# Causal attention stage: small products spread over both units of a batch, and the output's normalisation moved from VectorE to GpSimd

## The chip, the cores and the metric

The kernel runs on one core of a Trainium2 chip. The metric is the device time of one execution in microseconds, the median over the runs. The engines are TensorE (PE in the profile; PEld is its weight loading), VectorE (DVE), ScalarE (ACT), GpSimd (POOL) and SyncE (SP), whose queue issues nearly all DMAs here.

## The reference, cut to what matters

```python
# x: (8, 1024, 256) fp32; 16 heads of width 16
mu, var = mean(x), mean((x - mu) ** 2)                    # over the last axis
xn = (x - mu) / sqrt(var + 1e-6) * ln_g + ln_b
q, k, v = split(xn @ w_qkv.T + b_qkv)                     # each (b, 16, s, 16)
scores = where(causal, q @ k.T / 4, -inf)
probs = softmax(scores / 0.1) * clip(sigmoid(xn @ w_ent.T + b_ent), 0.1, 2.0)   # the gate is per key
attn = ((probs @ v) @ w_out.T + b_out) * 0.1
x = layernorm(x + attn)                                   # eps 1e-5: "the output" of the causal stage
x = layernorm(x + ffn(x))                                 # local and routed attention: not touched
```

## The kernel before, in words

The program has two parts, one behind the other: `causal_attention`, which writes the normalised rows to `x1_scratch` (x_scratch in the profile), and `feed_forward`, which reads them. The second begins when every engine has left the first. Only the first is changed.

The causal stage works on 16 units: batch b, and head group hg of 8 heads, u = 2b + hg. A unit takes 96 beats (n = 0 to 95). All five engines run through the same list of steps and beats, each with its own instructions, and meet through semaphores; each engine's instructions run in program order.

In every beat TensorE makes one tile of scores in the layout query x key (L879, bank `psS[n % 3]`), from which VectorE takes the row maxima (L660 with the causal mask, L663 without), and one tile in the layout key x query (L888, with the mask added by L891 on the diagonal, bank `psT[n % 3]`), which ScalarE turns into exp (L569). The first kind runs 96 - SHIFT beats ahead of the second (`score_at`), so that the maxima are there when they are needed. TensorE can be three beats ahead of VectorE and of ScalarE, as there are three banks for each. Every eighth beat (n % 8 == 6) it makes the value products of two key tiles (L860).

The maxima of half a unit go through a chain of five small VectorE steps (`maxima(uu, half, stage)`: L616 negated maximum, L619 cast, L621 difference, L623 cast, L625 difference), are transposed by TensorE (L803, "m0" and "m1"), copied (`maxima_out`, L631), stored and loaded again by SP (`maxima`, L374 and L377) into the rows of `qs` that the second kind of products reads.

All other products of TensorE are "small": they are written into one bank, `psM`, at fixed beats, the slots, and each waits until the one before it has been emptied (`task_before`). Per batch they are: "xt", four groups of four transposes of the normalised input (L812, emptied by ScalarE, L529); "pj", the query and key projections of a unit (L835), emptied in four steps: ScalarE L538 (bf16 part), VectorE L725 (rest), ScalarE L545 (second part), GpSimd L478 (third part); "v", the value projection (L826, emptied by VectorE L698 or L703); "ot", the transposes of the value products (L817), of which VectorE takes the row sums' reciprocals (L638) and the quotients (L649, into `AO`); "at", the transposes of `AO` (L812, emptied by ScalarE L551 into `AOT`); "y", the output product (L842), with VectorE L740 adding it to `xres`, L745 and L750 taking its moments, GpSimd L484 and L486 making 1/deviation by a power, VectorE L770 normalising, GpSimd L494 multiplying with the two routing tokens and ScalarE L561 summing the products. `xres` is the residual: loaded by SP (L386) at the start of a batch's first unit, and the bias added by one GpSimd instruction (L451).

"ot" number k is head quad k // 2 and token half k % 2; k = 3 belongs to the unit before. "at" number k is column half k // 2 (the head group) and token half k % 2.

The three parts of each projected unit are written to DRAM (`parts_out(half)`, two DMAs of 384 KB, L351 and L352) and read again as stacks, rows regrouped by head (`stacks(half)`, twelve DMAs of 128 KB, L366 and L368). They are for the unit two steps ahead. `parts_out(0)` waits until the stacks of the unit before have been read.

The order is written out by hand in the slot tables. A step that reads a slot has it as `n - offset in SLOT`, so every part of a task follows its slot by a fixed number of beats. Before the first unit there are two steps, (-1, 0) and (-1, 1), that only prepare; behind the last one, step (8, 0) finishes the last batch's output with banks of its own.

## Time and profile before

| | us |
|---|---|
| median of 3 runs | 2582.24 |
| lowest, highest | 2580.3, 2582.35 |
| the profiled execution | 2573.22 |
| its span, first to last instruction | 2571.5 |

The rows below come from that one execution. The first score product of the causal stage starts at 50.8 us, the first full unit at 94.3 us, the last product of the last unit's exp tiles ends at 1366.8 us, and the second part of the program starts at 1393.8 us. "Busy" is the time in which an engine had an instruction running; the matmuls' ends are modelled.

### The profile page before, as it was taken

The page shows a single profiled execution, that of the slowest core. Times are in us where ns is not written, and L with a number is a line of the kernel's source. Part 1 is how long each engine was busy: PE and PEld are TensorE (multiplying, and loading weights), DVE is VectorE, ACT ScalarE, POOL GpSimd, SP SyncE. Part 2 cuts the span into 40 slices and gives each one's busy share as a digit, 9 for nine tenths or more (in the row PEclk, how much of TensorE's full clock was granted, in tenths as well). Part 3 has the DMA queues.
Part 4 walks back from the last instruction along what each step waited for, and adds up shares of the span by engine and source line. Part 5 has one row for each costly group of instructions (what it writes and reads, how often), then busy time and mean ns, then how long its engine had stood idle before and what let it go on. Part 6 is the DMA issues. An engine that isn't in the chain of part 4 may idle for free. (4 is left out here: it accounts for less than half of the span.)

```text
span 2571.5 us, 42696 instructions
## 1 busy us (share of the span) xinstructions
PE 2328.3 (91%) x14763; PEld 1285.7 (50%) x14763; DVE 1836.2 (71%) x5284; ACT 1464.4 (57%) x3272; POOL 639.5 (25%) x559
## 2 busy tenths in 40 slices
PE   5899999999999999999895999999999987999994
PEld 2345444444444444445442566666666654555552
DVE  4878777887878878877763567676667863477676
ACT  2365666666666666666573466666664223565552
POOL 4101212211212112131022122221212135345613
PEclk8899999999999999999997999999999998999997
DMA  7543444425344353434213000000000003333324
GB/s 131 104 76 56 99 78 79 80 52 108 76 76 83 61 109 68 67 74 70 44 35 107 25 17 9 17 9 17 9 17 9 1 11 101 91 84 89 92 55 90
DMA packets 138565, 159.17 MB, mean 62 GB/s; under 512 B 23218, under 2 KB 108637, under 8 KB 138256
## 3 DMA queue, kind: packets, MB, share of 16 engines
q1 hardware_dynamic: 128560, 140.09, 27.2%
q0 software_dynamic: 9216, 14.78, 3.0%
q8 instruction: 119, 1.95, 0.3%
q10 hardware_dynamic: 576, 1.57, 0.2%
q14 instruction: 94, 0.77, 0.1%
HBM read 105.18 MB, written 61.74 MB: 65 GB/s over the span
## 5 line engine op out<-in xcount | busy, mean ns | idle before, releaser
L569 ACT ACTIVATE pf<-psT 128x512 f32<-128x512 f32 (+3 forms) x1536 | 672.4, 497 | 390.2 <-PE psT L891 297.2
L660 DVE CUSTOM_DVE_ANT_0 psS<-psS,mask_qk 128x128 f32<-128x128 f32 (+3 forms) x1024 | 495.4, 500 | 208.6 <-PE psS L879 205.7
L879 PE MATMUL psS<-ks,qs 96*128 96x512 bf16 (+3 forms) x1536 | 504.5, 332 | 33.8 <-DVE m L660 15.6
L888 PE MATMUL psT<-qs,ks 99*128 99x512 bf16 (+3 forms) x1536 | 491.8, 328 | 9.6 <-ACT pf L569 8.1
L663 DVE TENSOR_REDUCE m<-psS 128x1 f32<-128x512 f32 x512 | 350.3, 684 | 48.2 <-PE psS L879 45.5
L860 PE MATMUL psO<-pf,vx 128*32 128x512 f32 (+3 forms) x3072 | 292.9, 499 | 0.0
L879 PEld LDWEIGHTS psS<-ks,qs 96*128 96x128 bf16 x1536 | 150.1, 98 | 266.1 <-issue 93.9
L1428 POOL TENSOR_TENSOR l_pn<-l_pr,l_rs 128x1024 f32<-128x1024 f32 x64 | 121.3, 1896 | 549.3 <-DVE l_rs L1657 549.2
L891 PE MATMUL psT<-mask_kq,ident_b 128*128 128x128 bf16 x1024 | 223.6, 220 | 0.0
L888 PEld LDWEIGHTS psT<-qs,ks 99*128 99x128 bf16 x1536 | 150.7, 98 | 115.6 <-ACT pf L569 68.6
L1395 POOL DMA_INDIRECT chosen_scratch<-h_xb,rowT x128 | 128.5, 1004 | 120.2 <-DVE h_xb L1833 74.6
L860 PEld LDWEIGHTS psO<-pf,vx 128*32 128x32 f32 x3072 | 80.7, 110 | 135.0 <-issue 78.7
L660 DVE DVE_READ_ACCUMULATOR2_ANT m<- 128x1 f32 x1024 | 144.1, 141 | 0.0
L835 PE MATMUL psM<-xnT,wqk 128*128 128x512 f32 x244 | 131.9, 626 | 10.6 <-DVE rest L725 10.6
L1849 DVE TENSOR_REDUCE h_nm<-h_psS 128x1 f32<-128x512 f32 x128 | 82.3, 684 | 75.0 <-PE h_psS L2108 75.0
L1502 ACT ACTIVATE l_pT<-l_psP 128x512 f32<-128x512 f32 x128 | 69.5, 595 | 114.9 <-PE l_psP L1997 113.7
L891 PEld LDWEIGHTS psT<-mask_kq,ident_b 128*128 128x128 bf16 x1024 | 101.1, 99 | 62.8 <-issue 1.8
L2040 PE MATMUL l_psYZ<-l_wo,l_aT 128*128 128x256 f32 x512 | 126.0, 390 | 4.7 <-DVE l_aT L1790 4.2
L1645 DVE TENSOR_REDUCE l_nmax<-l_psS 128x8 f32<-128x1024 f32 x64 | 78.3, 1223 | 65.7 <-PE l_psS L1964 65.7
L1952 PE MATMUL l_psX<-l_xhT,l_wq 128*128 128x512 f32 x256 | 122.2, 612 | 3.0 <-DVE l_xhT L1641 3.0
L1952 PE MATMUL l_psX<-l_xhT,l_wkv 128*128 128x512 f32 x256 | 123.1, 605 | 0.0
L2040 PEld LDWEIGHTS l_psYZ<-l_wo,l_aT 128*128 128x128 f32 x512 | 97.8, 194 | 49.8 <-issue 21.5
(281 smaller groups left out, 4080.6 us busy)
## 6 DMA issues: line engine op xcount, KB each, us to landing
qs<-part_scratch SPq DMA_DIRECT2D x192, 128.0 KB, 6.2
ks<-part_scratch SPq DMA_DIRECT2D x192, 128.0 KB, 6.7
part_scratch<-qp SPq DMA_DIRECT2D x32, 384.0 KB, 2.6
part_scratch<-kp SPq DMA_DIRECT2D x32, 384.0 KB, 3.4
xin<-in_L_attn_x_dram SPq DMA_DIRECT2D x8, 1024.0 KB, 12.5
xres<-in_L_attn_x_dram SPq DMA_DIRECT2D x8, 1024.0 KB, 15.3
x_scratch<-xn SPq DMA_DIRECT2D x32, 256.0 KB, 2.1
l_xu<-x_scratch SPq DMA_DIRECT2D x16, 512.0 KB, 3.9
```

The costliest lines, as they stand in the source:

```text
L569: act.activation(pf[:, m % RING, h, 0:w], psT[:, n % 3, 0:w], ACT.Exp, scale=SCALE).then_inc(ex, 1)
L660: v.tensor_tensor_reduce(out=psS[:, ns % 3, 0:w], in0=psS[:, ns % 3, 0:w], in1=mask_qk[:, 512 - w:512], scale=1.0, scalar=-3e38, op0=ALU.a ...
L663: v.tensor_reduce(m2[:, i, j, c:c + 1], psS[:, ns % 3, 0:w], AX.X, ALU.max).then_inc(mx, 1)
L835: last = pe.matmul(to, wqk[:, part, col:col + P], xnT[:, part, 512 * half:512 * half + 512], start=part == 0, stop=part == 1)
L860: last = pe.matmul(psO[VP * h:VP * h + VP, a - 512 * c:512], vx[g][:, j, 4 * qd + h, :], pf[:, pm % RING, h, 0:w], start=j == 0, stop=j == ...
L879: pe.matmul(psS[:, ns % 3, 0:w], qs[g1][0:QK_ROWS, i, P * j:P * j + P], ks[g1][0:QK_ROWS, i, a:a + w], start=True, stop=True).then_inc(sc, 1)
L888: last = pe.matmul(psT[:, n % 3, 0:w], ks[hg][:, i, P * j:P * j + P], qs[hg][:, i, a:a + w], start=True, stop=not diag)
L891: last = pe.matmul(psT[:, n % 3, 0:P], ident_b[:], mask_kq[:], start=False, stop=True)
L1395: pool.indirect_dma_start(out=chosen[b][:, :], out_offset=bass.IndirectOffsetOnAxis(ap=rowT[:, at:at + 1], axis=0), in_=xb[b % 2][:, c, :] ...
L1428: pool.tensor_tensor(pn[:], l_pr[:], l_rs[:, 1, :].unsqueeze(2).to_broadcast([P, FH, P]), ALU.mult).then_inc(s_n, 1)
L1952: last = pe.matmul(out, lhs, rhs, start=kt == 0, stop=kt == KT - 1)
L2040: last = pe.matmul(psY, l_aT[:, ft, :], lw_o[:, ft, :], start=ft == 0, stop=ft == FT - 1)
```

## The change

1. SHIFT goes from 32 to 28, and all slots are set anew: the four "pj" of the first unit move from its first half to its second, "y" from the second half to the middle, and "at" is split over both units of a batch: k = 0 at beat 2 of the second unit, k = 1 at its beat 88, k = 2 and 3 at beats 2 and 27 of the next first unit. (`at_no` numbers them.)
2. The maxima's chain runs in three beats, one step, two steps, two steps, in place of five beats; it starts one beat later behind its half of the scores for m1.
3. The first unit's stacks are loaded together with the other half at the end of the unit, as its parts are ready only then. In the step before everything the load of the second batch's x is issued behind the stacks' load, and not at its head.
4. The output's normalisation, two instructions a chunk of 256 tokens, is done by GpSimd right behind its power, in the beat Y_SLOT + 6, and not by VectorE in the beat Y_SLOT + 7.

```diff
--- before.py
+++ after.py
@@ -211,18 +211,19 @@
         CHUNK_ENDS = (3, NCH - 1)
         ITEMS = NQD * NCH
 
-        SHIFT = 32
-        M1_SLOT = 37
-        XT_SLOT = (9, 12, 15, 18)
-        PJ_SLOT = {0: (23, 28, 33, 39), 1: (9, 15, 20, 26)}
-        AT_SLOT = (48, 51, 55, 58)
-        Y_SLOT = (66, 71, 76, 81)
-        V_SLOT = (40, 44, 49, 55, 65, 71, 76, 81)
-        GATE_SLOT, VX0_SLOT, VX1_SLOT = 58, 66, 10
-        OT_SLOT = {0: {45: 3, 61: 0, 89: 1, 92: 2}, 1: {32: 3, 58: 0, 61: 1, 84: 2}}
-        M0_SLOT = {0: 87, 1: 87}
-        M0_CHAIN, M1_CHAIN = BEATS // 2 + 1 + SHIFT, SHIFT
-        PARTS_OUT = {0: (35, 45), 1: (22, 33)}
+        SHIFT = 28
+        M1_SLOT = 33
+        XT_SLOT = (6, 15, 19, 23)
+        PJ_SLOT = {0: (65, 70, 79, 87), 1: (6, 15, 20, 25)}
+        AT_SLOT = {0: {2: 2, 27: 3}, 1: {2: 0, 88: 1}}
+        Y_SLOT = (37, 46, 51, 56)
+        V_SLOT = (29, 37, 41, 46, 55, 64, 69, 78)
+        GATE_SLOT, VX0_SLOT, VX1_SLOT = 49, 53, 10
+        OT_SLOT = {0: {10: 3, 42: 0, 61: 1, 75: 2}, 1: {11: 3, 51: 0, 60: 1, 74: 2}}
+        M0_SLOT = {0: 83, 1: 83}
+        M0_CHAIN, M1_CHAIN = BEATS // 2 + 1 + SHIFT, SHIFT + 1
+        CHAIN = {0: (0,), 1: (1, 2), 2: (3, 4)}
+        PARTS_OUT = {0: (78, 95), 1: (23, 36)}
         STAT_SLOT, NORM_SLOT = 62, 78
         TWO_PART = ("v", "pj", "y")
 
@@ -240,7 +241,7 @@
 
             u = 2 * b + hg
             if kind == "at":
-                return at_out, 4 * (b - 1) + k + 1
+                return at_out, at_no(b, hg, k)
             if kind == "v":
                 return v_sum, 8 * (b + 1) + k + 1
             if kind == "xt":
@@ -255,6 +256,10 @@
                 return o_out, chunk_no(u, k) + 1
             return y_sum, 4 * (b - 1) + k + 1
 
+        def at_no(b, hg, k):
+
+            return 4 * (b if hg else b - 1) + k + 1
+
         def chunk_no(u, k):
 
             return 4 * u + k if k < 3 else 4 * (u - 1) + 3
@@ -267,8 +272,9 @@
                 out[M1_SLOT] = ("m1", 0)
             out.update({s: ("ot", k) for s, k in OT_SLOT[hg].items() if f["tail" if k == 3 else "main"]})
             if f["epi"]:
-                out.update({s: ("at", k) for k, s in enumerate(AT_SLOT)})
                 out.update({s: ("y", k) for k, s in enumerate(Y_SLOT)})
+            if f["main"] if hg else f["epi"]:
+                out.update({s: ("at", k) for s, k in AT_SLOT[hg].items()})
             if f["vals"]:
                 out.update({s: ("v", k) for k, s in enumerate(V_SLOT)})
             if f["ahead"]:
@@ -377,7 +383,7 @@
                     sp.dma_start(qs[g][QK_ROWS:QK_ROWS + PARTS, 4 * half:4 * half + 4, :],
                                  stat_dram[half].rearrange("(c h t) k -> c h (t k)", c=PARTS, h=4)).then_inc(m_in, 16)
 
-                if hg == 0 and (mid or 0 <= b + 2 < B):
+                if hg == 0 and (mid or 0 <= b < B - 2):
 
                     need(sp, xn_ready, NT * (b + 2))
                     sp.dma_start(xin[:], x[b + 2].rearrange("(t p) n -> p t n", p=P)).then_inc(x_in, 16)
@@ -389,7 +395,7 @@
                         maxima(u, 1)
                     if f["proj"] and n in PARTS_OUT[hg]:
                         parts_out(PARTS_OUT[hg].index(n))
-                    if f["proj"] and n == BEATS // 2:
+                    if f["proj"] and hg == 1 and n == BEATS // 2:
                         stacks(0)
                     if f["ahead"] and n == M0_SLOT[hg] + 1:
                         maxima(u + 1, 0)
@@ -399,9 +405,13 @@
                         sp.dma_start(x1_dram[b - 1][2 * P * k:2 * P * k + 2 * P, :].rearrange("(t p) n -> p t n", p=P),
                                      xn[:, 2 * k:2 * k + 2, :]).then_inc(x1_out, 16)
                 if f["proj"]:
-                    if not mid and (b, hg) == (-1, 0):
-                        need(sp, stk[0][0], 192)
+                    if hg == 0:
+                        stacks(0)
                     stacks(1)
+                if (b, hg) == (-1, 0):
+                    sp.wait_ge(stk[0][0], 192)
+                    need(sp, xn_ready, NT)
+                    sp.dma_start(xin[:], x[1].rearrange("(t p) n -> p t n", p=P)).then_inc(x_in, 16)
 
             every_step(sp, step)
             sp.wait_ge(x1_out, 16 * 4 * B)
@@ -438,7 +448,7 @@
                 f = flags(b, hg, mid)
                 u = 2 * b + hg
                 for n in range(BEATS):
-                    if not mid and (b, hg, n) == (-1, 0, 46):
+                    if not mid and (b, hg, n) == (-1, 0, 94):
                         need(pool, pj_lo, 4)
                         for g in range(2):
                             need(pool, k_ones, g)
@@ -484,6 +494,10 @@
                         pool.tensor_tensor(rstd2[:, t], mv2[:, t, 1], eps_out[:, t], ALU.add).then_inc(rs2_chain, 1)
                         need(pool, rs2_chain, i + 1)
                         pool.tensor_tensor(rstd2[:, t], rstd2[:, t], mhalf[:, t], ALU.pow).then_inc(rstd2_ready, 1)
+                        need(pool, rstd2_ready, i + 1)
+                        for tt in (2 * k, 2 * k + 1):
+                            pool.tensor_scalar(xn[:, tt, :], xn[:, tt, :], mv2[:, tt, 0:1], rstd2[:, tt:tt + 1],
+                                               ALU.subtract, ALU.mult).then_inc(y_done, 1)
                     if f["epi"] and n - 9 in Y_SLOT:
 
                         k = Y_SLOT.index(n - 9)
@@ -544,10 +558,10 @@
                         need(act, pj_rest, 4 * (u + 2) + k + 1)
                         act.activation((kp if isk else qp)[:, 1, 512 * half:512 * half + 512], rest[:, k % 2, :],
                                        ACT.Copy).then_inc(pj_mid, 1)
-                    if f["epi"] and n - 1 in AT_SLOT:
-                        k = AT_SLOT.index(n - 1)
+                    if (f["main"] if hg else f["epi"]) and n - 1 in AT_SLOT[hg]:
+                        k = AT_SLOT[hg][n - 1]
                         kt, half = divmod(k, 2)
-                        need(act, at_ps, 4 * (b - 1) + k + 1)
+                        need(act, at_ps, at_no(b, hg, k))
                         act.activation(AOT[:, kt, 512 * half:512 * half + 512], bank_of("at", b, hg, k), ACT.Copy).then_inc(at_out, 1)
                     if f["epi"] and n - 11 in Y_SLOT:
 
@@ -665,12 +679,14 @@
                         chunk_sums(OT_SLOT[hg][n - 1])
                     if n - 2 in OT_SLOT[hg] and f["tail" if OT_SLOT[hg][n - 2] == 3 else "main"]:
                         chunk_out(OT_SLOT[hg][n - 2])
-                    if f["main"] and 0 <= n - M1_CHAIN <= 4:
-                        maxima(u, 1, n - M1_CHAIN)
+                    if f["main"] and n - M1_CHAIN in CHAIN:
+                        for stage in CHAIN[n - M1_CHAIN]:
+                            maxima(u, 1, stage)
                     if f["main"] and n == M1_SLOT + 1:
                         maxima_out(u, 1)
-                    if f["ahead"] and 0 <= n - M0_CHAIN <= 4:
-                        maxima(u + 1, 0, n - M0_CHAIN)
+                    if f["ahead"] and n - M0_CHAIN in CHAIN:
+                        for stage in CHAIN[n - M0_CHAIN]:
+                            maxima(u + 1, 0, stage)
                     if f["ahead"] and n == M0_SLOT[hg] + 1:
                         maxima_out(u + 1, 0)
                     if f["norm"] and 0 <= n - STAT_SLOT < NT:
@@ -725,7 +741,7 @@
                         v.scalar_tensor_tensor(out=rest[:, k % 2, :], in0=bank_of("pj", b, hg, k), scalar=bqk[:, 2 * isk + hg:2 * isk + hg + 1],
                                                in1=src, op0=ALU.add, op1=ALU.subtract).then_inc(pj_rest, 1)
 
-                    for stage in (13, 5, 3, 2, 7, 9):
+                    for stage in (13, 5, 3, 2, 9):
                         if not f["epi"] or n - stage not in Y_SLOT:
                             continue
                         k = Y_SLOT.index(n - stage)
@@ -755,7 +771,7 @@
                                 at = bass.ds(NT * (b - 1), NT) if mid else slice(NT * (b - 1), NT * b)
                                 for route in range(ROUTES):
                                     v.tensor_copy(scol[:, route, at], sr[:, route, :]).then_inc(s_out, 1)
-                        elif stage == 9:
+                        else:
                             if b == B:
                                 need(v, y_done, 2 * e + 2)
                                 need(v, s_dot, 2 * ROUTES * 4 * (B - 1))
@@ -764,11 +780,6 @@
                                                            scalar=0.0, op0=ALU.mult, op1=ALU.add,
                                                            accum_out=sr[:, 1, tt:tt + 1]).then_inc(s_last, 1)
                                 need(v, s_last, 2 * k + 2)
-                        else:
-                            need(v, rstd2_ready, e + 1)
-                            for tt in (2 * k, 2 * k + 1):
-                                v.tensor_scalar(xn[:, tt, :], xn[:, tt, :], mv2[:, tt, 0:1], rstd2[:, tt:tt + 1],
-                                                ALU.subtract, ALU.mult).then_inc(y_done, 1)
 
             for t in range(NT):
                 moments(0, t)
@@ -806,8 +817,8 @@
                         src, done = (AO, at_ps) if kind == "at" else (xn, xt_ready)
                         if kind == "xt":
                             need(pe, xn_ready, NT * (b + 1) + 4 * half + 4)
-                        elif k == 0:
-                            need(pe, o_out, 4 * u)
+                        else:
+                            need(pe, o_out, 4 * (2 * b if hg else 2 * b - 1) + 3 + half)
                         for t in range(4):
                             last = pe.transpose(to[:, P * t:P * t + P], src[:, 4 * half + t, P * kt:P * kt + P], ident[:])
                     elif kind == "ot":
```

## Rows read from the trace of the kernel before

**Rows 1.** The page, busy time: engine, us, share of the span, instructions.

```profile
PE 2328.3 (91%) x14763; PEld 1285.7 (50%) x14763; DVE 1836.2 (71%) x5284; ACT 1464.4 (57%) x3272; POOL 639.5 (25%) x559
```

**Rows 2.** Busy time by stretch, one batch: from:to, length, engines, granted clock, DMA share, GB/s.

```profile
610.47:657.68 47.21, 43.85 (x310) 22.98 (x302) 36.89 (x125) 29.57 (x81) 12.26 (x15) 0.97 0.38 72
657.68:694.76 37.08, 34.41 (x236) 16.09 (x240) 29.45 (x97) 26.95 (x66) 7.13 (x6) 1.00 0.50 95
694.76:739.27 44.51, 40.32 (x326) 23.11 (x319) 36.44 (x132) 24.61 (x57) 3.73 (x3) 1.00 0.30 38
739.27:775.92 36.65, 33.14 (x234) 15.54 (x236) 27.11 (x86) 26.53 (x58) 9.81 (x5) 1.00 0.63 124
sum 165.45, PE 151.72 PEld 77.73 DVE 129.89 ACT 107.67 POOL 32.94; mean PE 37.93 PEld 19.43 DVE 32.47 ACT 26.92 POOL 8.23
```

**Rows 3.** TensorE's waits, 95 to 1367 us: for whom, us in total, times, longest.

```profile
PE psM L803 <- DVE mp L625: 24.5, 22, 2.3
PE psM L817 <- DVE AO L649: 18.7, 15, 1.3
PE psS L879 <- DVE m L660: 9.9, 27, 2.7
...
PE psM L817 <- DVE vst L703: 8.8, 7, 1.4
...
PE psM L817 <- DVE mt L631: 5.4, 8, 0.7
```

**Rows 4.** Busy time by stretch, inside the same batch: PE, PEld, DVE, ACT, POOL.

```profile
610.47:634.30 23.83, 22.12 (x174) 11.40 (x167) 15.32 (x48) 12.91 (x34) 1.16 (x1) 0.94 0.57 98
634.30:657.50 23.20, 21.72 (x138) 11.59 (x136) 21.42 (x77) 16.48 (x48) 10.96 (x14) 1.00 0.19 45
...
715.00:739.27 24.27, 22.05 (x170) 11.45 (x163) 21.53 (x84) 14.27 (x28) 2.39 (x3) 1.00 0.06 8
```

**Rows 5.** Groups of instructions: VectorE from 95 to 1367 us, then GpSimd.

```profile
L770 DVE TENSOR_SCALAR xn<-xn,mv,rstd 128x256 f32<-128x256 f32 x56 | 20.4, 406 | 0.2
...
L494 POOL TENSOR_TENSOR prod<-xn,toks 128x512 f32<-128x512 f32 x60 | 76.2, 1292 | 46.5 <-DVE xn L770 46.5
...
L486 POOL TENSOR_TENSOR rstd<-rstd,mhalf 128x2 f32<-128x2 f32 x32 | 22.4, 699 | 2.5
L1423 POOL COPY acc<-l_xu 128x1024 f32<-128x1024 f32 x16 | 16.6, 1037 | 0.0
```

**Rows 6.** ScalarE's waits, 95 to 1367 us.

```profile
ACT junk L561 <- POOL prod L494: 41.1, 28, 2.0
```

**Rows 7.** Timeline around a first unit's start and its chain; then the cast's shortest, median, longest.

```profile
578.88 0.32 SPq L366 DMA_DIRECT2D qs<-part_scratch  x1
...
600.83 4.54 POOL L451 TENSOR_TENSOR xres<-xres,bo 128x2048 f32<-128x2048 f32 x1 [16.01 <-DMA xres<-in_L_attn_x_dram]
...
604.43 0.98 DVE L619 CAST mp<-mn 128x32 bf16<-128x32 f32 x1
...
L619 DVE CAST mp<-mn x32: 116/176/3095, 83.9 to 1331.4; 128x32 bf16<-128x32 f32 x32
```

**Rows 8.** DMA while twelve stacks load: from:to, length, clock, DMA share, GB/s.

```profile
584.00:587.00 3.00, 1.00 1.08 131
```

**Rows 9.** Timeline of TensorE: the first score products, the first full unit.

```profile
50.82 0.50 PE L879 MATMUL psS<-ks,qs 96*128 96x128 bf16 x3 [1.12 <-DMA ks<-part_scratch]
...
94.30 0.61 PE L879 MATMUL psS<-ks,qs 96*128 96x512 bf16 x1 [1.17 <-DMA qs<-max_scratch]
```

**Rows 10.** Timeline of the causal stage's tail.

```profile
1369.89 1.53 PE L812 MATMUL psS<-ident,AO 128*128 128x128 f32 x12 [0.81 <-DVE AO L649]
...
1376.85 0.71 POOL L486 TENSOR_TENSOR rstd<-rstd,mhalf 128x2 f32<-128x2 f32 x1
...
1380.97 0.69 POOL L486 TENSOR_TENSOR rstd<-rstd,mhalf 128x2 f32<-128x2 f32 x1
...
1393.27 0.25 DVE L757 COPY scol<-sr 128x8 f32<-128x8 f32 x2 [0.74 <-ACT junk L561]
```

## The prediction, on record before the changed kernel ran

> **What bounds the kernel now.** I read the page first: TensorE is busy for 91% of the span, VectorE for 71% [rows 1]. The change touches only the causal stage, which in the list of instructions runs from 0 to about 1393 us; what follows is the same work in the same order, so all that counts is how much earlier or later the causal stage ends. In its middle everything repeats with the batch. The copies of the turned maxima (L631, at slots 37 and 87, so 46 and 50 beats apart) cut one batch into four stretches of 47.21, 37.08, 44.51 and 36.65 us, 165.4 together, or 0.94, 0.81, 0.89 and 0.80 us a beat [rows 2]. TensorE is busy for 151.7 of the 165.4, VectorE for 129.9, ScalarE for 107.7. So TensorE has at most 13.7 us to give in a batch, about 100 us in 7.5 batches; 7.5 is what the eight batches are worth here, as the last has no projections and values to make and its second unit is paced by ScalarE.
>
> Who makes TensorE wait is in its list of waits. From 95 to 1367 us the transposes and small products into the one bank psM wait 24.5 us for the last step of the maxima's chain (L625), 18.7 for the output's division (L649), 8.8 for a value chunk (L703) and 5.4 for the copy of the maxima (L631): 57.4 us in 52 waits, of up to 2.3 us. The scores wait only 9.9 us for VectorE's masked maxima (L660) [rows 3]. These are waits of a small product for the emptying of the one before it: the slots in question are two or three beats apart (58 to 61, 81 to 84, 87 to 89, 89 to 92).
>
> The third view is the busy time inside the stretches. In the first half of the 47.21 us (610.5 to 634.3) VectorE is busy 15.3 of 23.8 us, 64%; in the second, from the first y to the maxima's transpose (634.3 to 657.5, slots 66 to 87), 21.4 of 23.2, 92%, at 1.1 us a beat; where the statistics and the normalisation of the next batch lie (715.0 to 739.3) it is 21.5 of 24.3, 89% [rows 4]. So the output's layer norm runs at VectorE's pace, and the rest at TensorE's pace plus waits.
>
> **The change, part by part.** Work per batch on TensorE is unchanged. Slots per unit were 22 and 18 and are 20 and 20; the smallest distance between two of them was 2 and is 4, the largest gap was 18 beats (87 to the next 9) and is 11 (87 to the next 2).
>
> *Waits for psM and for the chain.* The chain's last step was due one or two beats ahead of its transpose (beat 36 for slot 37, 85 for 87), and is now two (31 for 33) or four (79 for 83). All pairs of slots that are behind the 57.4 us get at least four beats. I take the waits as nearly gone, but not the time: while TensorE waits, VectorE works off scores, and it is itself 79% busy. The bounds are 0 and 57.4 (70 with the smaller rows of the same kind); between ends this far apart I take the half of 70, **-35 us**.
>
> *VectorE's relief.* The two normalisations of a chunk take 0.73 us together (20.4 us for 56 instructions in seven batches) [rows 5], four times a batch: 2.9 us. They leave a stretch in which VectorE is 92% busy, which also grows from 66-81 to 37-56, so it is not fully VectorE's any more. Bounds 0 and 20.4; I take three quarters, **-15 us**.
>
> *GpSimd's new work.* No row shows a two-step operation with column scalars on GpSimd. The nearest are a copy of 1024 columns in 1037 ns (260 ns for 256) and a two-input product of 512 in 1292 ns (646 for 256) [rows 5]; with VectorE's own 406 ns between them I take 500, bounds 260 and 650. A chunk then takes GpSimd 0.70 for the power (its row is there too), 1.0 for the normalisation and 2.6 for the two products, some 4.6 us with the small add in front and the waits between, for slots 5 beats (about 4.2 to 4.7 us) apart: it just keeps up. Who stands behind it is ScalarE, whose row sums (L561) already wait 41.1 us in 28 waits, 1.5 us each, for the products [rows 6]. Before, the products started after VectorE's beat 7 behind the slot, now they start 2.1 us after its beat 5, so nearly at the same time. I cost it at nothing; TensorE's cover is the three banks of psT, three beats or about 2.5 us. If the normalisation took 650 ns, the fourth chunk would be some 2 us late and the wait of ScalarE reach 3.5 us, of which 1 us would come through to TensorE, 7 us in all.
>
> The Trainium skill (GPSIMD Engine Reference, section 4.1, Engine selection) speaks against this move: elementwise work with two inputs is about twice as slow on GpSimd as on VectorE, with one input about even. Rows 5 agree for the products. By twice VectorE's 406 ns, an estimate, the normalisation would take 0.81 us and the late fourth chunk would cost 11 us in place of none.
>
> *The maxima's chain against the residual's add.* A single GpSimd instruction, the add of the bias to xres (L451, 4.54 us), starts when the load lands, 600.83, which is 22 us after the unit's first DMA at 578.88. VectorE's small casts and differences do not run beside it: the cast L619 took 0.98 us in this batch, up to 3.1 in others, where its median is 0.18 [rows 7]. That the cast ends with the add is what the trace shows. The Trainium skill (SBUF — State Buffer, section Who interferes with whom) has the rule: a VectorE operation that uses both its SBUF ports and a GpSimd one exclude each other for a whole instruction; by it a cast met at the add's start would be held for all 4.5 us. The chain moves from beats 32-36 to 29-31, some 20 to 22 us into the unit: right at the start of the add. If it is met, VectorE stands for up to 4 us, of which about 2.5 are covered by the three banks of psS. I charge 1 us in each of six batches, **+6 us**; bounds 0 and 6 x 4 = 24. Two dependent steps in one beat add a semaphore wait of some 0.1 us each on VectorE, which I put with it.
>
> *The transfers.* The first unit's projection moves to beats 65-87, so all 24 stack loads of the next unit come at once at the start of the second unit. Twelve of them keep the DMA engines full for 12 us, at about 120 GB/s [rows 8]. The parts land some 2 us into the unit, the first twelve stacks at about 15, where the first score needs them at beat 28 (22 us); the second twelve at about 27 us, and SP's queue stands there until then with the next parts (beat 23) and the maxima's exchange (beat 34, needed at 48, 38 us). All are in time with 5 us or more to spare: 0 us. Their cover is those beats.
>
> *The ends.* Start: four more scores run ahead of the first unit's products. That stretch (50.82 to 94.30, with a last wait of 1.2 us for the maxima) is 64 beats at 0.66 us [rows 9]; four more are +2.6, less the wait of 1.2 that the earlier exchange removes: +1. The second x load is issued some 36 us later, behind all stacks, and should land near 67 us, ahead of the first moments at beat 62 (about 71 us): 0, and up to +5 if it is late. Tail: two of four AO transposes are done earlier (1.53 us of them are in line, -1.3). From chunk to chunk VectorE and GpSimd alternate at 4.1 us, and the normalisation is in that ring: four times 2 x 0.50 for 0.73 makes +1.1, the first y evacuation now comes behind the first chunk's dot product (+1.5), and there is one handover more in each ring (+1): **+2 to +3** [rows 10]. With the start, **+4 us**.
>
> Sum: -35 - 15 + 6 + 4 = -40 us against the profiled execution of 2573.2 (a span of 2571.5 and 1.7 around it). The median of the runs is 2582.2, 9 us more; I carry the difference over: 2582.2 - 40 = **2542 us**.
>
> **The rivals.**
> - *All of TensorE's waits come back as time.* The small products fill the gaps that VectorE leaves, every wait of [rows 3] goes, and both terms count in full: -(90 + 20) + 10 = -100, 2482 us. Against it: the new slots are not matched to the eight-beat rhythm of the value products. Chance 7%.
> - *The waits only change their name.* TensorE waits less for psM and more for L660 and its unmasked twin L663, since VectorE is 92% busy around the output and 89% around the statistics; then only part of its relief is left: -15 + 10, 2577 us. For it: [rows 4]. Against it: VectorE has 35 us a batch idle. Chance 13%, of which a third is within 0.2%.
> - *Slower: the residual's add holds the chain.* Each of the chains in the first unit meets the add at its start, VectorE stands 4 us, the transpose at slot 33 waits behind the chain, and TensorE with it: +24; if the psM term is then a quarter, -17, and the relief nothing, the sum is +11, 2593 us. It decides from about 3 us a batch on. Against it: it needs beats 30 and 31 to fall behind 22 us. Chance 8%.
> - *Slower: the change doesn't do what it says on the transfers.* The 24 stacks don't land in order, the first half is there at 27 us and not 15, the scores of beat 28 wait 5 us in each of seven batches, +35, and with it 2577; from 11 us late on it is slower than before. Against it: in the trace each stack lands 6.2 to 6.7 us after its issue and the x loads behind them last, so in order. Chance 5%.
> - The forecast has the remaining 67%.
>
> **How the numbers follow.** Within 0.2% is 2577 to 2587, about what a measurement of this kernel can tell from no change. Faster: the forecast, the first rival, half or more of the second: 0.83. Same 0.06, slower 0.11. The forecast's own terms allow -35 to be -10 or -70 and the relief 0 to -20, so about -80 to -10 around -40; the range reaches from 2500 to 2580 and leaves out the end of the first rival and most of the slow ones.
>
> **What would show it.** Waits of L817 and L803 for L649, L703, L631 and L625 in TensorE's list under 15 us in place of 57; a batch in 159 to 160 us in place of 165.4; the line of the normalisation on GpSimd between 260 and 650 ns; the waits of ScalarE for the products at 30 to 60 us; a tail from the last value product to the ffn's first instruction 2 to 3 us longer; L619 short in the first units. The prediction is wrong if the waits for L660 and L663 grow by what the psM waits lose, if ScalarE's waits for GpSimd exceed 2.5 us each and TensorE waits for L569, or if DMAs turn up in TensorE's list at beat 28.

## The result and the profile after

The changed kernel takes 2644.65 us in the median (2638.81 to 2650.16) where the kernel before takes 2581.69: a ratio of 1.0244, 95% interval 1.0221 to 1.0267, 63 us slower. Forecast was 2542, 40 us faster, with 2500 to 2580 as the range. The profiled execution has a span of 2636.8 us for 2571.5, a mean granted clock of 0.963 for 0.974, and the second part of the program, which is unchanged, starts 67.4 us later (1461.2 for 1393.8).

The causal stage as a whole, cut in all eight batches at SyncE's stores of the turned maxima (us; a column adds up to the start of the second part; m0 and m1 are the transposes of the maxima of a unit's first and second half; the last two columns are kernels of the experiments, of 2576.5 and 2559.4 us):

| | before | after | new slots, add in eight, VectorE normalises | the same, row sums two beats later |
|---|---|---|---|---|
| up to the first store | 90.4 | 88.6 | 88.4 | 88.5 |
| first unit's m1 to next m0, 50 beats | 357.1 | 429.2 | 388.6 | 370.9 |
| then to second unit's m1, 46 beats | 291.5 | 316.2 | 318.4 | 316.3 |
| then to next batch's m0, 50 beats | 309.4 | 281.6 | 279.4 | 281.5 |
| then to first unit's m1, 46 beats | 284.9 | 275.8 | 258.2 | 256.9 |
| last store to second part | 60.5 | 69.8 | 65.1 | 63.0 |

The new slots carry other work in each stretch (work has moved from the last two of the four stretches into the first two), so against the kernel before only the sums tell, 67 us more. Beside the third column, which has the same slots, the change as made loses its time around the first unit: 40.6 us behind its maxima's transpose and 17.6 ahead of it. The profiled execution of the kernel before was 9 us under its median, so that the third column's sum, 4.6 us above the first, is no loss.

The lines that answer to [rows 1]: TensorE and VectorE are busy for smaller shares, GpSimd for 80 us more.

```profile
PE 2365.4 (90%) x14763; PEld 1293.7 (49%) x14763; DVE 1826.7 (69%) x5220; ACT 1461.4 (55%) x3272; POOL 719.0 (27%) x623
```

One batch, cut as in [rows 2] at the copies of the turned maxima (now slots 83 and 33, so 50 and 46 beats apart; columns as there). The first stretch is the second unit up to slot 83, then over the change of batch to slot 33 of the first unit, then the first unit up to its slot 83; the last row is the stretch ahead of these three, from the first unit's slot 83 to the second unit's slot 33.

```profile
547.03:587.46 40.43, 38.57 (x300) 20.92 (x303) 34.30 (x127) 23.88 (x56) 3.76 (x3) 1.00 0.45 80
587.46:623.03 35.57, 30.68 (x247) 15.82 (x240) 29.21 (x88) 23.15 (x54) 6.39 (x2) 0.97 0.58 106
623.03:679.53 56.50, 49.17 (x296) 24.32 (x298) 36.04 (x125) 32.74 (x92) 26.62 (x27) 0.93 0.10 34
505.68:547.03 41.35, 39.05 (x260) 18.10 (x261) 29.98 (x94) 27.42 (x62) 6.05 (x6) 1.00 0.73 98
sum 173.85, PE 157.48 PEld 79.16 DVE 129.53 ACT 107.19 POOL 42.81; mean PE 39.37 PEld 19.79 DVE 32.38 ACT 26.80 POOL 10.70
```

173.9 us a batch for 165.4. VectorE's busy time is the same to 0.4 us although 2.9 us of normalisation have left it, since the held cast shown below counts as busy for its whole 3.6 us; TensorE is busy for 5.8 us more for the same products, and the granted clock is at its full level in two stretches and under it in the other two, 0.93 in the one of 56.5 us, in which GpSimd works 26.6 us.

TensorE's waits from 95 to 1436 us, which answer to [rows 3] (L814 turns the maxima, L837 makes values, L890 and L899 are the scores and their transposes; L639 is the chain's last step):

```profile
PE psT L899 <- ACT pf L583: 51.8, 44, 3.1
PE psM L814 <- DVE mp L639: 23.5, 8, 4.0
PE psS L890 <- DVE m L674: 20.8, 71, 0.8
PE psM L837 <- DVE rest L741: 4.4, 7, 0.6
PE psM L814 <- DVE vx L714: 2.8, 7, 0.4
...
PE psS L890 <- DVE m L677: 2.6, 13, 0.3
```

Two lines of the same list before, that [rows 3] leaves out:

```profile
PE psS L879 <- DVE m L663: 9.4, 21, 0.8
...
PE psT L888 <- ACT pf L569: 8.1, 22, 0.6
```

The waits of small products for the emptying of psM did go: the output's division is down to 1.2 us and what is left is some 17 us in all, beside the chain. But L639 still has 23.5 us, in 8 waits and not in 22, six of them 3.0 to 4.0 us long; and the products that write psT wait 51.8 us for the exp on ScalarE, which was 8.1 us before. VectorE's maxima have 23.4 us in both forms, 20.8 with the mask (L674) and 2.6 without it (L677), for 9.9 and 9.4 before.

The groups on GpSimd, which answer to [rows 5], and ScalarE's wait for the products, [rows 6]:

```profile
L508 POOL TENSOR_TENSOR prod<-xn,toks 128x512 f32<-128x512 f32 x56 | 70.9, 1288 | 2.3
L499 POOL TENSOR_SCALAR xn<-xn,mv,rstd 128x256 f32<-128x256 f32 x56 | 68.0, 1223 | 2.9
...
L461 POOL TENSOR_TENSOR xres<-xres,bo 128x2048 f32<-128x2048 f32 x7 | 31.5, 4507 | 104.0 <-DMA xres<-in_L_attn_x_dram 104.0
```

```profile
ACT junk L575 <- POOL prod L508: 44.9, 22, 3.7
```

The normalisation takes 1223 ns on GpSimd, three times VectorE's 406, and nearly twice the upper bound of 650 that the prediction took from the products. A chunk is then 6.1 us. GpSimd's timeline in one batch shows what follows (the bracket is the idle time before):

```profile
643.50 0.20 POOL L494 TENSOR_TENSOR rstd<-mv,eps_out 128x2 f32<-128x2 f32 x1 [2.99 <-DVE mv L766]
643.77 0.72 POOL L496 TENSOR_TENSOR rstd<-rstd,mhalf 128x2 f32<-128x2 f32 x1
644.60 2.43 POOL L499 TENSOR_SCALAR xn<-xn,mv,rstd 128x256 f32<-128x256 f32 x2
647.11 2.53 POOL L508 TENSOR_TENSOR prod<-xn,toks 128x512 f32<-128x512 f32 x2
649.57 0.21 POOL L494 TENSOR_TENSOR rstd<-mv,eps_out 128x2 f32<-128x2 f32 x1
...
655.70 0.19 POOL L494 TENSOR_TENSOR rstd<-mv,eps_out 128x2 f32<-128x2 f32 x1
```

These are the second, third and fourth chunk. They start at 643.50, 649.57 and 655.70 with no idle time between them, 6.1 us apart, where their slots are five beats apart, about 4.7 us (at the 0.94 us a beat of the first stretch of [rows 2]). Lateness grows by some 1.4 us a chunk. ScalarE waits for the products in its own order, 1.8, 1.0 and 3.2 us ahead of the first three of this batch's row sums, and the exp stands behind them.

The other event of the batch is the meeting of chain and residual add that [rows 7] showed at its edge. All engines, around 617 us:

```profile
616.50 4.50 POOL L461 TENSOR_TENSOR xres<-xres,bo 128x2048 f32<-128x2048 f32 x1 [15.59 <-DMA xres<-in_L_attn_x_dram]
...
617.40 3.63 DVE L637 CAST mp<-mr 128x32 bf16<-128x32 f32 x1
...
621.07 0.19 DVE L639 TENSOR_TENSOR mp<-mr,mp 128x32 bf16<-128x32 f32 x1
...
621.41 0.31 PE L814 MATMUL psM<-ident_b,mp 128*96 128x128 bf16 x1 [3.61 <-DVE mp L639]
```

The same time in stretches of 2 us (columns as in [rows 2]; the third number from the end is the granted clock):

```profile
618.00:620.00 2.00, 0.00 (x0) 0.00 (x0) 2.00 (x1) 0.58 (x2) 2.00 (x1) 1.00 0.00 0
620.00:622.00 2.00, 0.59 (x3) 0.35 (x4) 1.97 (x5) 0.00 (x0) 0.99 (x1) 0.81 0.00 0
622.00:624.00 2.00, 2.00 (x9) 0.94 (x8) 1.47 (x7) 1.13 (x2) 0.00 (x0) 0.50 0.08 17
624.00:626.00 2.00, 2.00 (x8) 1.48 (x7) 1.21 (x3) 1.04 (x3) 0.00 (x0) 0.50 0.06 16
626.00:628.00 2.00, 2.00 (x9) 0.77 (x12) 0.69 (x1) 0.27 (x1) 0.00 (x0) 0.50 0.00 0
628.00:630.00 2.00, 2.00 (x18) 0.55 (x11) 0.00 (x0) 0.22 (x1) 0.00 (x0) 0.98 0.00 0
```

The cast of 32 columns, usually 0.18 us, starts 0.9 us after the add and ends with it. TensorE stands for 3.6 us up to 621.4, and behind that the granted clock is 0.50, TensorE's lower level of 1.2 GHz, for the 6 us from 622 to 628, with TensorE busy all the time. So the wait of 3.6 us is followed by six more at half speed. It is alike behind the third chunk: TensorE waits 2.18 us for ScalarE up to 657.7, and the clock of 660 to 662 is 0.50.

The Trainium skill (SBUF — State Buffer, section Who interferes with whom) calls the port pair that VectorE and GpSimd share an exclusive lock; the trace agrees, with a cast of 3.63 us that ends with the add. The Trainium skill (GPSIMD Engine Reference, section 4.1, Engine selection) has elementwise work on VectorE and calls GpSimd about half as fast with two inputs and roughly at line rate with one; the normalisation has one tensor input and two column scalars, and here the trace disagrees, with 1223 ns for 406, and the measurement decides.

### The profile page after: what moved, and what is told of

Read it like the earlier page. It is cut to its first block and busy times, and to the rows that moved or that the text cites. A ratio compares the mean times of both kernels' runs of the same rounds, so it can differ in the third digit from the quotient of the medians.

```text
span 2636.8 us, 42720 instructions
## 1 busy us (share of the span) xinstructions
PE 2365.4 (90%) x14763; PEld 1293.7 (49%) x14763; DVE 1826.7 (69%) x5220; ACT 1461.4 (55%) x3272; POOL 719.0 (27%) x623
## 5 line engine op out<-in xcount | busy, mean ns | idle before, releaser
L674 DVE CUSTOM_DVE_ANT_0 psS<-psS,mask_qk 128x128 f32<-128x128 f32 (+3 forms) x1024 | 496.0, 498 | 260.5 <-PE psS L890 257.9
L899 PE MATMUL psT<-qs,ks 99*128 99x512 bf16 (+3 forms) x1536 | 503.8, 335 | 54.4 <-ACT pf L583 51.8
L890 PE MATMUL psS<-ks,qs 96*128 96x512 bf16 (+3 forms) x1536 | 515.5, 340 | 37.9 <-DVE m L674 25.6
L677 DVE TENSOR_REDUCE m<-psS 128x1 f32<-128x512 f32 x512 | 349.3, 682 | 55.7 <-PE psS L890 55.2
L890 PEld LDWEIGHTS psS<-ks,qs 96*128 96x128 bf16 x1536 | 153.1, 100 | 252.6 <-DVE m L674 88.4
L899 PEld LDWEIGHTS psT<-qs,ks 99*128 99x128 bf16 x1536 | 152.8, 100 | 176.5 <-ACT pf L583 119.0
L846 PE MATMUL psM<-xnT,wqk 128*128 128x512 f32 x244 | 137.3, 649 | 11.3 <-DVE rest L741 10.9
L674 DVE DVE_READ_ACCUMULATOR2_ANT m<- 128x1 f32 x1024 | 144.9, 141 | 0.0
L1656 DVE TENSOR_REDUCE l_nmax<-l_psS 128x8 f32<-128x1024 f32 x64 | 78.3, 1223 | 65.7 <-PE l_psS L1975 65.7
```

The lines of the kernel that those rows point to most:

```text
L674: v.tensor_tensor_reduce(out=psS[:, ns % 3, 0:w], in0=psS[:, ns % 3, 0:w], in1=mask_qk[:, 512 - w:512], scale=1.0, scalar=-3e38, op0=ALU.a ...
L677: v.tensor_reduce(m2[:, i, j, c:c + 1], psS[:, ns % 3, 0:w], AX.X, ALU.max).then_inc(mx, 1)
L846: last = pe.matmul(to, wqk[:, part, col:col + P], xnT[:, part, 512 * half:512 * half + 512], start=part == 0, stop=part == 1)
L890: pe.matmul(psS[:, ns % 3, 0:w], qs[g1][0:QK_ROWS, i, P * j:P * j + P], ks[g1][0:QK_ROWS, i, a:a + w], start=True, stop=True).then_inc(sc, 1)
L899: last = pe.matmul(psT[:, n % 3, 0:w], ks[hg][:, i, P * j:P * j + P], qs[hg][:, i, a:a + w], start=True, stop=not diag)
```

## The experiments

Theory: three things add up. The waits for psM only changed their name, so the slots bring next to nothing; GpSimd's normalisation makes ScalarE late; the residual's add meets the chain. All times below are medians of 4 to 12 executions. Each ratio, with its 95% interval, is against the kernel before as it ran beside that kernel, at 2578.6 to 2582.4 us; so between kernels of different experiments a distance of 3 or 4 us means nothing.

**One part undone at a time.** The normalisation back on VectorE in beat Y_SLOT + 7:

```diff
-                        for tt in (2 * k, 2 * k + 1):
-                            pool.tensor_scalar(xn[:, tt, :], ...).then_inc(y_done, 1)
+                        elif stage == 7:
+                            need(v, rstd2_ready, e + 1)
+                            for tt in (2 * k, 2 * k + 1):
+                                v.tensor_scalar(xn[:, tt, :], ...).then_inc(y_done, 1)
```

> The changed kernel with the output's normalisation back on VectorE, in the beat Y_SLOT + 7; all slots stay new. Theory A (GpSimd's normalisation, 1.22 us each, makes ScalarE wait, TensorE idle and its clock fall to one half): the wait of ScalarE for the products falls from 70 us to about 40, TensorE's waits for L583 in the output's stretch go, the stretch from the first unit's beat 34 to 84 falls from 56.5 to about 50 us, the tail is 5 us shorter; 2644 - 50 = about 2595 us. Rival B (the slots themselves cost it): 2635 to 2645 us.

Measured: 2610.5 us, 1.0108 (1.0072 to 1.0144), 34 us back of the 50 that theory A expected. The residual's add in eight instructions, with the normalisation left on GpSimd (VectorE's count of the adds, `xr_ok`, goes with it):

```diff
-                        pool.tensor_tensor(xres[:], xres[:], bo[:].unsqueeze(1)..., ALU.add).then_inc(xr_ok, 1)
+                        for t in range(NT):
+                            pool.tensor_tensor(xres[:, t, :], xres[:, t, :], bo[:], ALU.add).then_inc(xr_ok, 1)
```

> The changed kernel with the residual's bias add on GpSimd cut into eight instructions of 256 columns, about 0.6 us each, so that VectorE's cast never stands behind one of 4.5 us. Theory C (the cast held for 3.6 us leaves TensorE idle, and its clock is then at one half for some 7 us): 6 batches x 6 us = -36, about 2608 us; TensorE's wait of 23.5 us for L639 falls below 6. Rival D (the hold is made up for later): 2635 to 2645 us.

Measured: 2615.7 us, 1.0134 (1.0103 to 1.0164); TensorE's wait for L639 falls from 23.5 to 6.0 us, and the longest cast L637 from 4.06 to 0.73 us. That is 29 us back of the 36 expected. The slow clock goes too: around the add of the same batch, in stretches of 2 us from 607 to 631, the granted clock is 1.00 in every one. Both edits together:

> Both edits: new slots, normalisation on VectorE, add in eight. If A and C are the whole loss and add: 2644 - 50 - 36 = about 2558 us, some 24 us below the kernel before, which is then what the slots alone are worth. If the slots are a loss by themselves: above 2585 us.

Measured: 2576.5 us, 0.9985 (0.9970 to 1.0000). It is 18 us above the expected 2558 and below the rival's 2585; the two edits bring 68 us together and 63 one by one. So the add costs 29 us (2644.7 - 2615.7) or 34 (2610.5 - 2576.5), the normalisation on GpSimd 34 or 39 us, and what is left is 6 us faster by the medians than the kernel before beside it (2582.4), 4 by the ratio, with an interval that reaches 1. What is left is the new slots with the shorter chain and the moved loads, which were not tried apart; "the new slots" below means all three. The normalisation alone, in the old kernel:

> The kernel before with only the normalisation moved to GpSimd, old slots. Theory A: GpSimd needs 6.1 us a chunk where the slots are 5 beats (5.5 us) apart, ScalarE waits 2 to 4 us for the later chunks, and the tail grows by 5 us: 2582 + 30 = about 2612 us (2600 to 2630). Rival B (the slots are the cost, the move is hidden): 2575 to 2590 us.

Measured: 2602.4 us, 1.0081 (1.0051 to 1.0112), 20 us slower and inside theory A's range. There the slots stand at 66 to 81, also five beats apart, ScalarE waits 84.2 us for the products where it waited 41.1, and TensorE waits 29.7 us for ScalarE where it waited 8.1.

**What the old kernel loses to the add.** The split add alone in the old kernel:

> The kernel before, with the residual's add on GpSimd in eight instructions of 256 columns and nothing else. It says how much of the 2576.5 us of the kernel with the new slots alone comes from the split add and how much from the slots. Theory: the old chain met the add now and then (the cast took up to 3.1 us), but mostly at its end, so the split brings 2 to 10 us, 2572 to 2580, and the new slots are then worth 0 to 4 us less than nothing. Rival: the old chain loses nothing to the add, 2579 to 2584, and the slots are worth 5 us.

Measured: 2578.2 us, 0.9996 (0.9981 to 1.0011): nothing that can be measured. 2578.2 by itself lies in the theory's range, but the kernel before ran at 2578.6 beside it, so it is the rival that holds: nothing was lost. The old chain was held too, but had beats to spare. Its longest cast, in the kernel before, and the transpose behind it:

```profile
1252.87 3.10 DVE L619 CAST mp<-mn 128x32 bf16<-128x32 f32 x1
...
1258.08 0.23 PE L803 MATMUL psM<-ident_b,mp 128*96 128x128 bf16 x1 [1.08 <-DVE mp L625]
```

TensorE waits 1.08 us there, and 1.33 us at 1101.14, where the cast was not held at all. So the new slots alone are worth 2576.5 against 2578.2: 2 us, by the ratios 3, which is inside the intervals.

**Why the slots bring nothing.** In the kernel of 2576.5 us TensorE waits for psT 32.9 us, and ScalarE 26.4 for the products. That is not all of it. Five batches, from the store of the third unit's m1 on, in the kernel before, in that of 2576.5 us and in the one of the next experiment (columns as in [rows 2]):

```profile
280.55:1102.46 821.91, 755.68 (x5468) 388.69 (x5464) 652.16 (x2190) 538.40 (x1301) 164.78 (x145) 0.99 0.44 78
```

```profile
272.66:1097.59 824.93, 766.79 (x5463) 387.53 (x5462) 645.23 (x2191) 533.88 (x1301) 172.77 (x184) 1.00 0.45 77
```

```profile
278.05:1100.69 822.64, 755.63 (x5462) 388.17 (x5460) 647.91 (x2191) 540.09 (x1301) 172.59 (x184) 1.00 0.45 78
```

In the second TensorE's waits are 10 us shorter in sum than in the first (55.5 for 65.6: psM loses 33, psT gains 18 and psS 4), and its busy time is 11 us longer for the same products at no lower a clock. So some two thirds of the waits came back as other waits, and the rest as busy time, which no list of waits shows. Why it grew is not shown. Two single changes and both together. The first moves the two-part products off the beats of the value products:

```diff
-        PJ_SLOT = {0: (65, 70, 79, 87), 1: (6, 15, 20, 25)}
-        Y_SLOT = (37, 46, 51, 56)
-        V_SLOT = (29, 37, 41, 46, 55, 64, 69, 78)
+        PJ_SLOT = {0: (65, 72, 80, 88), 1: (8, 16, 20, 24)}
+        Y_SLOT = (36, 44, 49, 57)
+        V_SLOT = (28, 36, 40, 44, 52, 64, 68, 80)
```

(and five entries of OT_SLOT to match)

> The new kernel with both known costs taken out (normalisation on VectorE, residual add in eight instructions), which took 2576.5 us, and its two-part small products moved off the beats that also carry a value product. Theory: where a small product stands next to a value product, TensorE works 3 to 4 us in one piece with no scores for the other engines to start on, and VectorE and ScalarE run dry; that uses up what the spread gave. Then the waits of psT's transposes for ScalarE fall from 34 to under 25 us and the time to 2540 to 2560. Rival: the waits of the products went into others that do not depend on which beat they stand in, because TensorE, VectorE and ScalarE are all nearly full; then 2570 to 2582.

Measured: 2576.3 us, 0.9986 (0.9971 to 1.0002). The waits for ScalarE fall from 32.9 to 23.1 us, as the theory said, and TensorE's busy time is back at its 755.6 us, but the time stays: others for psM come in their place (8.2 and 7.7 us lead), and the sum of the waits in the five batches is 64.6. My theory of the beats, that leaving the value products' beats brings time, fell here; the rival's range holds. The second moves ScalarE's row sums (and VectorE's copy of them, from 13 to 15):

```diff
-                    if f["epi"] and n - 11 in Y_SLOT:
+                    if f["epi"] and n - 13 in Y_SLOT:
```

> The same 2576.5 us kernel, with ScalarE's row sums and their copy two beats later behind the normalisation, and nothing else. Theory that ScalarE's wait for the prods delays the exp, and the exp the next transposes: waits of ScalarE for prods fall by over half, the waits of psT's transposes for ScalarE from 34 to about 15 us, the time to 2555 to 2565. Rival: the wait only changes its name, 2570 to 2582.

Measured: **2559.4 us, 0.9918 (0.9898 to 0.9937)**, faster than both kernels. ScalarE's wait for the products goes from 26.4 us in 22 waits to 0.3 in one. TensorE's wait behind it, 95 to 1345 us, in the kernel of 2576.5 and then in this one:

```profile
PE psT L900 <- ACT pf L579: 32.9, 37, 2.6
```

```profile
PE psT L900 <- ACT pf L579: 11.3, 21, 1.1
```

26 us of ScalarE's waits were 22 of TensorE's and 17 us of the time, as the theory had it.

> Both edits together, the small products off the value products' beats and the row sums two beats later. If the two gains are separate they add: 2525 to 2550. If both remove the same wait of TensorE for ScalarE: no better than the better one of the two. If neither matters: 2570 to 2582.

Measured: 2567.8 us, 0.9950 (0.9932 to 0.9969). By its number this is the second expectation, no better than the better one of the two, but that one does not say why the moved slots make it 8 us worse. Waits for psM lead again (10.6 and 7.8 us); that they are the cause is not shown. Then the later sums in the old slots, one beat, with the split add:

> The kernel before with the split add and ScalarE's row sums and their copy one beat later (the last one that fits behind its late y slots). Theory: the later row sums are worth as much in the old slots as in the new (17 us there for two beats): 2560 to 2570, and the new slots bring nothing of their own. Rival: in the old slots TensorE hardly waits for ScalarE (8 us in all), so the later sums bring under 4 us, and the 2559.4 us need the new slots and the later sums together: 2572 to 2580.

Measured: 2574.4 us, 0.9986 (0.9970 to 1.0002), 4 us under the same kernel without them. The rival holds: ScalarE's wait for the products falls from 40.9 to 14.7 us, but in the old slots TensorE hardly waited for ScalarE (6.8 us, now 6.4). With the sums out of the way the new slots are worth 15 us (2574.4 to 2559.4), without that 2; this is the nearest to a proof that the row sums ate most of what the slots bring, though the old slots have room for one beat and the new ones were given two. The two single steps add up to 6 us, and both together bring 19. Whether the second beat has a part in that was not tried.

**What the normalisation costs on GpSimd.** The row sums four beats later than in the changed kernel, with the normalisation on GpSimd and the split add:

> The new kernel with the normalisation left on GpSimd, the residual add in eight instructions, and ScalarE's row sums and their copy moved two beats later. Without the last edit it took 2615.7 us. Theory that GpSimd's normalisation (1.22 us a part) costs time through ScalarE, which waits in order for prods that are late: with the later slot most of the 39 us between 2615.7 and 2576.5 comes back, 2575 to 2590. Rival: it costs because GpSimd's chunk of 6.1 us is longer than the 5 beats between two chunks, so lateness grows within a period whatever ScalarE does, or because GpSimd holds VectorE's port: then 2600 to 2616.

(The edit moves them from beat 11 behind the slot to beat 15, so by four beats and not by the two of this text.) Measured: 2587.2 us, 1.0024 (1.0009 to 1.0040): 28 of the 39 us to the kernel of 2576.5 came back, as the theory said, but beside 2559.4, which has the later sums and VectorE's normalisation, it is still 28 behind. Two kernels tell what that is, one with one of the two blocks back on VectorE, and a control with both there:

> The kernel with split add and row sums at Y_SLOT + 15 that took 2587.2 us with both blocks of a chunk normalised on GpSimd; here GpSimd normalises the first block and VectorE the second, so that a chunk takes GpSimd 0.20 + 0.72 + 1.22 + 2.57 = 4.9 us and not 6.1, where five beats last about 4.5. Theory that GpSimd's move costs by lateness, growing from chunk to chunk because the chunk is longer than the distance of the slots: most of the loss goes with the first 1.2 us, 2560 to 2570. Rival, each normalisation on GpSimd costs its share wherever it stands: half of the way back, 2571 to 2580.

> The control for it: normalisation on VectorE, split add, row sums at Y_SLOT + 15, so four beats later than in the changed kernel and two later than in the 2559.4 us kernel. If two beats are all that the products need, it is the same 2555 to 2563, and the whole distance to 2587.2 belongs to GpSimd's normalisation. Rival: later row sums hold back GpSimd's next products, which share one buffer, and cost something: 2565 to 2575, so that only a part of the distance is the normalisation's.

Measured: 2562.3 us, 0.9935 (0.9918 to 0.9952), and 2559.3, 0.9919 (0.9888 to 0.9950). The control is no slower than with the sums two beats earlier. The first normalisation on GpSimd costs 3 us, which the intervals don't tell from nothing, the second 25. With both blocks ScalarE still waits 22.4 us for the products and TensorE 26.7 for ScalarE, with one block 0.3 and 13.0. GpSimd's chunks in one batch, both blocks and one:

```profile
629.43 0.20 POOL L494 TENSOR_TENSOR rstd<-mv,eps_out 128x2 f32<-128x2 f32 x1 [3.03 <-DVE mv L766]
...
635.50 0.21 POOL L494 TENSOR_TENSOR rstd<-mv,eps_out 128x2 f32<-128x2 f32 x1
...
641.58 0.20 POOL L494 TENSOR_TENSOR rstd<-mv,eps_out 128x2 f32<-128x2 f32 x1
```

```profile
618.81 0.20 POOL L494 TENSOR_TENSOR rstd<-mv,eps_out 128x2 f32<-128x2 f32 x1 [4.23 <-DVE mv L766]
...
623.83 0.20 POOL L494 TENSOR_TENSOR rstd<-mv,eps_out 128x2 f32<-128x2 f32 x1
...
628.85 0.21 POOL L494 TENSOR_TENSOR rstd<-mv,eps_out 128x2 f32<-128x2 f32 x1
```

6.1 us apart, and 5.0 (the four terms in the expectation make 4.7 and not 4.9). Five beats are 4.8 us in the control (most of its 50-beat stretches last 48 us). With equal prices the first would have cost as much as the second; so it is lateness past a limit, and not a price that each instruction has. Last, what is dear in the instruction, in a single execution:

> The kernel with GpSimd's normalisation and row sums two beats later (2587 us), where the first block of 256 columns of a chunk is normalised in the two-step instruction as before and the second in two instructions of one step each. It measures what the dear part is. If each column scalar costs (the engine walks slowly over every operation): the single steps take about 600 ns each and the pair as long as the 1223 ns of the two-step form. If it is the combined form that is slow: the single steps take 260 to 350 ns each, and the pair under 700.

```profile
L500 POOL TENSOR_SCALAR xn<-xn,mv,rstd 128x256 f32<-128x256 f32 x28 | 34.3, 1225 | 3.1
...
L503 POOL TENSOR_SCALAR xn<-xn,mv 128x256 f32<-128x256 f32 x28 | 26.0, 930 | 0.0
L506 POOL TENSOR_SCALAR xn<-xn,rstd 128x256 f32<-128x256 f32 x28 | 26.0, 929 | 2.6
```

(Here too the row sums are four beats later.) Neither expectation: a single step takes 930 ns and the second in the same instruction only 295 more. The form with a column scalar is dear from the first step on; an add of two tensors of the same 256 columns took 727. With its longer chunks that one execution took 2599.9 us.

## Why the prediction was wrong, step by step

The forecast was -40 and the time went up by 63, 103 us apart. Four terms make it, by some 27 us (the ends with it), 15, 37 and 26.

- *Waits for psM and for the chain, -35.* The premise held (nearly all of these waits went), the worth didn't. Alone, with VectorE normalising and the add split, all of the slots, ends included, bring 2 us against the old kernel with the same add, where the sum had -31. The failed step is the half of 70 us that I took as gain, on the argument that "while TensorE waits, VectorE works off scores". In the kernel of 2576.5 us the waits came back above all as psT's for ScalarE, 32.9 us, which I had not looked at, since its 8.1 us stood below the others; VectorE's maxima grew only from 19.3 to 23.5 us (the "only 9.9" of the prediction left out the unmasked form, with 9.4); and a third came back as busy time. This is the rival *the waits only change their name*, with ScalarE in VectorE's place. (The first rival's 90 us are not the sum of [rows 3], which is 67.)
- *VectorE's relief, -15.* No gain shows: the kernel with half of the normalisation taken off VectorE is at 2562.3, its control with all of it on VectorE at 2559.3. No run has the relief without GpSimd's new work, so the 34 to 39 us of the next term are the two together.
- *GpSimd's new work, 0.* The mis-sized term, +34 to +39. I bounded it by 260 and 650 ns from a copy and a product, of which neither has a column scalar; it is 1223. The mechanism was in the text (the fourth chunk late, ScalarE, then TensorE), as was its limit, "it just keeps up"; at 5.0 us a chunk the loss was 3 us, at 6.1 it was 28 with late row sums and 39 without. Of the signs set beforehand, TensorE's wait for the exp came; ScalarE's waits were 2.0 us in the mean and 3.7 at most, where "over 2.5 each" was set. A term at its limit, with a duration that no row shows, should have had its upper bound carried to "cannot keep up".
- *The maxima's chain against the residual's add, +6.* The mis-sized term, +29 to +34. The rival *the residual's add holds the chain* had the mechanism and the place, with 4 us in each batch, 24; the wait is that (3.0 to 4.0 us of TensorE idle in six batches, 22 in all), and the slow clock behind it, which the sum had nowhere, brings it higher. The failed step is the 2.5 us of cover from the three banks of psS: in the batch shown TensorE stood still for all of the 3.6 us.
- *The transfers, 0*, held: TensorE's list has no DMA in the middle. *The ends, +4*: from the last turned maxima to the second part is 69.8 us for 60.5, of which 2.3 is the earlier slot; with VectorE normalising it is 65.1. So 7 us, most of it the slow normalisation in the tail's ring.

Each slower case of the prediction had its chance as a case by itself, 8% for the collision and none for a normalisation that cannot keep up. Here two of them and the renamed waits came together, and the range, which ended at 2580, had room for none.

## What to carry to other kernels

Work moved to an engine that is idle most of the time still has to fit between two of its slots: compare the chunk's time there with the distance of the slots, at the worst price for a form that no row shows, and follow who waits in order behind it. When one wait is taken from the bound engine, look at the smallest of its other waits too, since that is where the time may turn up; here the gain came only when the row sums were put behind the products as well. A long GpSimd instruction is worth cutting where a short VectorE one on the critical chain may meet it.

## What the runs showed of the hardware that was not expected

GpSimd takes 1223 ns for a two-step operation with column scalars over 128x256 fp32, 930 for one step, 727 for an add of two tensors, where VectorE takes 406 for the two steps. A granted clock of 0.50 for 6 us followed a stand of TensorE of 3.6 us, with TensorE busy in all of the six. And a residual add of 4.5 us in the other engine's way cost nothing that can be measured with the chain spread over beats 32 to 36, and 29 to 34 us with it packed into 29 to 31.
